# A kernel of seven chained layers on eight cores: the first mixture stage on its own table of slots, finer waits, and latent rows ahead of the stack

## The chip, the cores and the metric

The kernel runs on all 8 cores of one Trainium2 chip. Each core works on 2 of the 16 sequences (512 tokens of width 128, float32) and never speaks to another. The time is in microseconds on the device, of the slowest of the 8 cores. Engines are called as the profile calls them: PE (matrix products), DVE (vector), ACT (scalar, activation), POOL (general), SP (issues DMAs).

## The reference, cut to what matters

```python
x = x + 0.5 * _L0_ffn_ref(_layernorm(x), ...)   # mixture: softmax gate over 8 experts, kept where >= 0.1
x = x + _L0_attn_ref(_layernorm(x), ...)        # causal attention, 16 heads, keys from a 32-wide latent
x = x + 0.5 * _L0_ffn_ref(_layernorm(x), ...)   # the same mixture again
x = x + 0.5 * _L1_ffn_ref(_layernorm(x), ...)   # the two nearest of 32 prototypes, rank-16 products
x = x + _L1_attn_ref(_layernorm(x), ...)        # local windows of attention
x = x + 0.5 * _L1_ffn_ref(_layernorm(x), ...)   # prototypes again
```

The mixture: `gate = softmax(x @ gate_w + gate_b)`, masked and normalised, then `out += w[:, e] * (x @ expert_w[e] + expert_b[e])` over the 8 experts.

## The kernel before

All of x stays on the chip. Tokens stand in 4 tiles of 128 per sequence (k = 0 to 3). Every engine runs a program written out by hand; engines meet at semaphores only. Large stages (`Latent`, `Local`) run in the foreground. Smaller ones (`Moe`, `Proto`, `Weights`, `Fold`) are cut into numbered ticks, and `Side` runs the next few ticks of the same plan on each engine between foreground instructions. A tick number is only an order: on each engine the instructions stand in the order of their ticks, and each waits for what it needs.

The first stage of the launch is one such plan alone: `Moe` for sequence 0, in whose gaps `Prepare` turns and multiplies the latent stage's weights. `Prepare.tensor` and `Prepare.scalar` go through t = 0 to 65; at each t they first do the preparation group n whose `PE_AT[n]` (or `ACT_AT[n]`) is t, then the mixture's tick t. There are 11 groups: 0 and 1 turn query weights (4 transposes of 128 x 128 each), 2 and 3 turn the key and value weights (8 transposes of 32 x 32 each), 4 and 5 multiply 32 columns wide (`queries`), 6 and 7 multiply on 64 rows and 32 columns of the array (`outputs`), 8 to 10 turn prototype weights. ACT copies each group out of PSUM, and PE may write group n only when the copy of group n - 6 is done. Ahead of a group stand `WARM[n]` placeholder products (`keep_warm`, L48: identity times identity, two PE instructions each, nobody reads them).

The mixture's chain: DVE normalises, PE turns it (t = 12), ACT copies it (14), PE forms the gate's logits (16), ACT takes the exponentials (20), DVE forms the weights w (to 27), PE turns w (29), ACT copies that (31), PE adds the experts' biases (36). For each k, PE computes experts 0 to 3 into one bank (`LOW_AT`) and 4 to 7 into the other (`HIGH_AT`); DVE adds the four low ones to x (`LOW_OUT`), ACT scales the four high ones (`HIGH_OUT`), POOL sums them (`PAIR_AT`) and adds the sum to x (`ADD_AT`). The next low product waits for DVE's adds, the next high one for ACT's scaling. The four uses of `Moe` share these tables.

`Latent` begins when all four tiles of sequence 0 are added: DVE's statistics (L119 on `latent_bn`), normalisation, 16 placeholders and a transposition on PE, a copy, then three projections in the order `FIRST` = 2 (queries), 0 (the shared latent, `latS`), 1 (`lat`, used by the value product only). ACT and DVE split each projection into a high and a low part. Since the first query stack must exist at once, ACT writes its high half itself with 8 copies (L1226), DVE its low half with 8 more. The first score waits for the stack and for all three low parts (L1497, `score`).

`Proto` in its last use (`LAST`) stands alone at the end: ACT sums the squares of the normalised tokens of the four tiles, then copies their transposition out of PSUM, and PE's distance products wait for that copy.

Of the kernel before, what the change touches and what calls it, by code (L numbers as in the profile page):

```python
# [182 lines left out]


class Moe:

    TICKS = 65
    WARM = (0, 1, 5, 2)  # L190
    LOW_AT, HIGH_AT, LOW_OUT, HIGH_OUT, PAIR_AT, ADD_AT = (26, 44, 50, 59), (33, 41, 47, 55), (31, 46, 54, 61), (37, 44, 49, 55), (43, 51, 53, 59), (48, 53, 59, 64)

    def __init__(self, nc, sb, m):
        self.nc, self.m = nc, m
        self.norm = Norm(nc, sb, m, "moe")
        self.lg = sb("moe_logits", [P, NT, NE])
# [15 lines left out]
        self.mix = Chain(nc, "moe_mix_steps", 4 * NT + 1)  # L212

    def mixed(self, use, k):
# [3 lines left out]
    def vector(self, dve):  # L218
# [13 lines left out]
        def tick(use, b, t):  # L232
# [46 lines left out]
            for k in range(NT):  # L279
                if t == self.LOW_OUT[k]:  # L280
# [3 lines left out]
                elif self.LOW_OUT[k] < t < self.LOW_OUT[k] + 4:  # L284
                    add_low(use, b, k, t - self.LOW_OUT[k])
            if t == 38:
# [7 lines left out]
    def scalar(self, act):  # L294
# [15 lines left out]
        def tick(use, b, t):  # L310
# [11 lines left out]
            for k in range(NT):  # L322
                if t == self.HIGH_OUT[k]:
                    part_high(use, k, (4, 5))
                elif t == self.HIGH_OUT[k] + 1:
                    part_high(use, k, (6, 7))
        return tick

    def pool(self, pool):
# [19 lines left out]
        def tick(use, b, t):  # L349
            if t == 5:  # L350
                self.norm.pool_rstd(pool, use)
            for k in range(NT):
                if t == self.PAIR_AT[k]:
                    add_pairs(use, k)
                if t == self.ADD_AT[k]:
                    add_high(use, b, k)
        return tick

    def tensor(self, pe):
# [6 lines left out]
        def tick(use, b, t):  # L366
# [4 lines left out]
            elif t == 16:  # L371
                pe.wait_ge(norm.out.sem, norm.out.at(use))
                if use == 0:
                    pe.wait_ge(*m.first_loaded)
                nc.tensor.matmul(m.side[1][:, 0:NT * NE].rearrange("p (k e) -> p k e", e=NE), m.ident[:, :], bc(m.gate_b[:, :], 1, NT),
# [16 lines left out]
            for k in range(NT):  # L392
                if t == self.LOW_AT[k]:
                    if k:
                        pe.wait_ge(self.mix.sem, self.mixed(use, k - 1) + (k == 1))
                    else:
                        keep_warm(nc, m, m.side[0], self.WARM[use])
                    experts(k, 0, self.y_low)
                if t == self.HIGH_AT[k]:
                    if k:  # L400
# [8 lines left out]
class Proto:  # L409
# [133 lines left out]
    def scalar(self, act):  # L543
        nc, m = self.nc, self.m

        def tick(use, b, t):
            if t in (11, 12):
                act.wait_ge(self.norm.xn_done.sem, self.norm.xn_done.at(use))
                if use == self.LAST:

                    act.wait_ge(self.o.sem, self.o.at(use - 1))
                for k in ((0, 1), (2, 3))[t - 11]:
                    last = nc.scalar.activation(self.squares_out[:, k, :], self.norm.xn[:, k, :], ACT.Square,
                                                accum_out=self.x2[:, k:k + 1])
                if k == NT - 1:
                    last.then_inc(self.sq.sem, 1)
            elif t == 14:
                self.norm.scalar(act, use, self.norm_bank(use), self.xnT[:, :])
            elif t == 18:
                act.wait_ge(self.sq.sem, self.sq.at(use))  # L560
# [99 lines left out]
class Prepare:  # L660
# [4 lines left out]

    PE_AT = (18, 22, 26, 28, 28, 35, 36, 36, 49, 55, 57)
    WARM_FIRST, WARM = 24, (4, 3, 2, 0, 2, 5, 1, 4, 2, 2, 0)
    ACT_AT = (18, 21, 22, 31, 36, 36, 39, 48, 51, 59, 61)

    def __init__(self, nc, m, a, latent, weights):  # L670
# [11 lines left out]
        def carve(flat, rows, n):  # L682
# [17 lines left out]
        self.back = carve(pT, P, NPROTO).bitcast(mybir.dt.int32)  # L700
        self.first_loads = [
            (m.gate_w[:, :], a["gate_w"]),
            (m.gate_b[:, :], a["gate_b"].partition_broadcast(P)),
            (m.expert_w[:, :].rearrange("d (e o) -> d e o", o=D), a["expert_w"].rearrange("e d o -> d e o")),
        ]
# [20 lines left out]
        self.groups = len(self.transposes) + 4 + len(self.proto_transposes)  # L726
        m.first_loaded = (self.first_loaded, 16 * len(self.first_loads))
        m.prepared, m.masks_ready = (self.copied, self.groups), (self.masks_ready, 4)

# [3 lines left out]
    def sync(self, sp):  # L733
        m, a = self.m, self.a
        x_view = lambda b: a["x_in"][b].rearrange("(k p) d -> p k d", p=P)
        sp.dma_start(m.x[:, 0:NT, :], x_view(0)).then_inc(m.x_loaded[0], 16)
        for dst, src in self.first_loads:
            sp.dma_start(dst, src).then_inc(self.first_loaded, 16)
# [55 lines left out]
    def vector(self, dve, side):  # L794
        side.tick(18)
        dve.wait_ge(self.first_loaded, 16 * len(self.first_loads))
        side.finish()
        dve.wait_ge(self.masks_ready, 4)
# [295 lines left out]
class Latent:  # L1094
# [20 lines left out]
    PROLOGUE = 16  # L1115
    WARM = (16, 7)
    FIRST_STEPS, SWITCH = 8, 22
# [224 lines left out]
    def scalar(self, act, side):  # L1342
# [110 lines left out]
    def tensor(self, pe, side):  # L1453
# [29 lines left out]
        def score(u, beat):  # L1483
# [776 lines left out]
```

## Time and profile before

| | us |
|---|---|
| median of 3 runs | 465.58 |
| the 3 runs | 464.27, 465.58, 467.15 |
| the profiled execution, its own time | 463.02 |
| its span on the slowest core (6) | 461.5 |
| spans of the eight cores | 451.6 to 461.5 |
| PE busy on core 6, of the span | 389.4 (84%) |
| ACT, DVE, POOL busy | 247.9, 223.2, 162.1 |

The span is the time from the first to the last instruction of a core. "Granted clock" is the share of PE's full speed that the chip allowed it; in these profiles it is either 1.0 (2.4 GHz) or 0.5 (1.2 GHz) at any moment, and its changes fall at different moments on different cores.

### The profile page before, as it was taken

The numbers are of one execution on the slowest core, as the hardware profiler recorded it, in microseconds if no ns is written. First come the engines' busy times: TensorE is split into PE (matmuls) and PEld (weight loads), VectorE is DVE, ScalarE is ACT, GpSimd is POOL, SyncE is SP. The second block draws the span as 40 slices with busy tenths as digits, with TensorE's granted clock in tenths as the row PEclk, the third lists the DMA queues.
The fourth block names the chain that finished last, engine by engine and source line by source line (L and its number), as shares of the span: only waits on it lengthen the run. The fifth ranks groups of instructions, "written<-read, shape, count | busy, mean of one in ns | idle before, by whom it ended". The sixth has DMA issues, their size and how long they took to land. (4 is left out here: it accounts for less than half of the span.)

```text
span 461.5 us, 11443 instructions; the slowest of 8 cores (451.6 to 461.5 us)
## 1 busy us (share of the span) xinstructions
PE 389.4 (84%) x3715; PEld 291.7 (63%) x3715; DVE 223.2 (48%) x643; ACT 247.9 (54%) x892; POOL 162.1 (35%) x228
## 2 busy tenths in 40 slices
PE   6899656998898799899877739897979999989956
PEld 6885534565785667575555527556668877876835
DVE  2101544756556446865775274464543244454341
ACT  0313254788676668877781222566436665774312
POOL 5202401478645626656863010252203211241010
PEclk9765956899999899999999968995999999999987
DMA  6650001221315335312000000000000000000000
GB/s 161 143 151 1 2 0 29 64 60 36 81 42 155 92 99 185 87 42 52 3 0 1 1 1 2 1 3 2 0 2 1 4 1 1 4 1 2 1 23 24
DMA packets 20521, 18.02 MB, mean 39 GB/s; under 512 B 7536, under 2 KB 15536, under 8 KB 20208
## 3 DMA queue, kind: packets, MB, share of 16 engines
q1 hardware_dynamic: 17584, 13.10, 11.3%
q10 hardware_dynamic: 2880, 4.19, 2.8%
q8 instruction: 32, 0.52, 0.5%
q14 instruction: 25, 0.20, 0.1%
HBM read 7.32 MB, written 2.62 MB: 22 GB/s over the span
## 5 line engine op out<-in xcount | busy, mean ns | idle before, releaser
L1422 POOL TENSOR_TENSOR latent_p<-latent_p,latent_rinv 128x512 f32<-128x512 f32 (+1 forms) x96 | 83.6, 899 | 75.8 <-DVE latent_rinv L1290 75.8
L1365 ACT ACTIVATE latent_p<-bank,latent_nmax 128x128 f32<-128x128 f32 (+3 forms) x128 | 67.5, 541 | 20.7 <-DVE latent_nmax L1285 20.3
L1285 DVE TENSOR_REDUCE latent_nmax<-bank 128x1 f32<-128x384 f32 (+3 forms) x88 | 54.5, 636 | 22.0 <-PE bank L1499 21.9
L1497 PE MATMUL bank<-latent_stack,q_stack 128*128 128x128 f32 (+3 forms) x128 | 50.5, 445 | 16.9 <-ACT latent_p L1365 8.6
L1509 PE MATMUL bank<-ident,latent_p 128*128 128x128 f32 x320 | 44.3, 280 | 4.8 <-POOL latent_p L1422 3.0
L1739 POOL TENSOR_TENSOR local_p<-local_p,local_rinv 128x256 f32<-128x256 f32 x32 | 19.8, 620 | 77.7 <-DVE local_rinv L1787 77.7
L1887 ACT ACTIVATE local_p<-bank,local_nmax 128x65 f32<-128x65 f32 x128 | 38.6, 326 | 11.7 <-DVE local_nmax L1782 11.7
L1497 PEld LDWEIGHTS bank<-latent_stack,q_stack 128*128 128x128 f32 x128 | 25.5, 202 | 26.7 <-issue 26.2
L1373 ACT COPY latent_pT<-bank 128x512 f32<-128x512 f32 x56 | 32.5, 596 | 16.6 <-PE bank L1509 16.3
L1509 PEld LDWEIGHTS bank<-ident,latent_p 128*128 128x128 f32 x320 | 35.9, 144 | 7.8 <-issue 7.4
L363 PE MATMUL bank<-expert_w,moe_xnT 128*128 128x512 f32 x64 | 35.6, 655 | 2.8 <-ACT moe_wT L321 1.6
L228 DVE SCALAR_TENSOR_TENSOR x_res<-bank,moe_w,x_res 128x128 f32<-128x128 f32 x64 | 22.4, 349 | 17.8 <-PE bank L363 13.1
L2035 PE MATMUL bank<-M,local_zT 128*128 128x128 f32 x256 | 30.4, 278 | 0.0
L50 PE MATMUL bank<-ident 128*128 128x128 f32 x160 | 27.1, 331 | 3.8 <-POOL ident L760 2.8
L2035 PEld LDWEIGHTS bank<-M,local_zT 128*128 128x128 f32 x256 | 29.8, 195 | 0.0
L1499 PE MATMUL bank<-causal,identb 128*128 128x128 bf16 x128 | 29.3, 236 | 0.0
L50 PEld LDWEIGHTS bank<-ident 128*128 128x128 f32 x160 | 25.2, 240 | 6.5 <-issue 6.4
L1887 ACT ACTIVATION_READ_ACCUMULATOR local_p<-bank,local_nmax 128x1 f32 x128 | 27.9, 218 | 0.0
L1365 ACT ACTIVATION_READ_ACCUMULATOR latent_p<-bank,latent_nmax 128x1 f32 x128 | 27.6, 215 | 0.0
L1723 ACT COPY local_zT<-bank 128x512 f32<-128x512 f32 x32 | 17.4, 604 | 18.3 <-PE bank L2018 18.0
L305 ACT ACTIVATE moe_part<-bank,moe_w 128x128 f32<-128x128 f32 x64 | 18.8, 376 | 13.3 <-PE bank L363 13.3
L1522 PE MATMUL bank<-latent_pT,lat 128*32 128x128 f32 x640 | 24.6, 281 | 1.4 <-ACT latent_pT L1373 0.5
(233 smaller groups left out, 757.0 us busy)
## 6 DMA issues: line engine op xcount, KB each, us to landing
q_stack<-q_high SPq DMA_DIRECT2D x56, 64.0 KB, 2.0
q_stack<-q_low SPq DMA_DIRECT2D x56, 64.0 KB, 2.0
Wqk<-in_L_attn_w_qkv SPq DMA_DIRECT2D x2, 512.0 KB
products_per_g<-fold_buf ACTq DMA_DIRECT2D x1, 1024.0 KB, 7.2
rows_per_h<-products_per_g ACTq DMA_DIRECT2D x1, 1024.0 KB, 6.4
products_per_h<-fold_buf ACTq DMA_DIRECT2D x1, 1024.0 KB, 4.4
x_res<-in_L_attn_x_bld SPq DMA_DIRECT2D x2, 256.0 KB, 3.7
expert_w<-in_L_ffn_expert_w SPq DMA_DIRECT2D x1, 512.0 KB, 8.5
```

The lines of the kernel that those rows point to most:

```text
L50: nc.tensor.matmul(bank[:, 0:P], m.ident[:, :], m.ident[:, :], start=True, stop=True)
L363: nc.tensor.matmul(m.side[half], self.xnT[:, k * P:(k + 1) * P], m.expert_w[:, half * L:(half + 1) * L], start=True, stop=True).then_inc(s ...
L1285: nc.vector.tensor_reduce(self.nmax[:, u % 2, j0:j1], self.scored(u, beat), AX.X, ALU.max, negate=True).then_inc(self.mx.sem, 1)
L1365: nc.scalar.activation(self.p[:, u % self.PBUFS, j, 0:n], self.scored(u, beat)[:, j - j0, :], ACT.Exp, bias=self.nmax[:, u % 2, j:j + 1], ...
L1373: nc.scalar.copy(self.pT[:, u % 2, k, :], self.bank(job)).then_inc(self.back[False].sem, 1)
L1422: last = nc.gpsimd.tensor_tensor(pu, pu, bc(self.rinv[:, u % 4, j:j + 2], 2, end - start), ALU.mult)
L1497: nc.tensor.matmul(bank[:, j - j0, :], self.qS[:, (b * NG + g) % 2, j, qb * P:(qb + 1) * P], self.latS[:, b, 0:(qb + 1) * P], start=True, ...
L1499: last = nc.tensor.matmul(bank[:, j - j0, qb * P:(qb + 1) * P], m.identb[:, :], m.causal[:, :], start=False, stop=True, skip_group_check=True)
L1509: last = nc.tensor.transpose(bank[:, j * P:(j + 1) * P], self.p[:, u % self.PBUFS, j, k * P:(k + 1) * P], m.ident[:, :])
L1522: last = nc.tensor.matmul(bank[j * LD:(j + 1) * LD, 0:P], self.lat[:, b, k, :], self.pT[:, u % 2, k, j * P:(j + 1) * P], start=(k == 0), s ...
L1887: last = nc.scalar.activation(self.p[:, v % self.PBUFS, g, u % 2 * KW:(u % 2 + 1) * KW], self.scored(u)[:, g, :], ACT.Exp, bias=self.nmax[ ...
L2035: last = nc.tensor.matmul(bank[:, 0:D], self.zT[:, h, k * P:(k + 1) * P], m.M1[:, h, :], start=False, stop=(h == H - 1))
```

## The change

- `MoeHead` is a second set of the mixture's six tables, used for use 0 only (`on(use)`); uses 1 to 3 keep the old ones. One placeholder now stands ahead of the first low product.
- `Prepare` gets new tables: other places of the 11 groups, 9 placeholders at the start where 24 stood, and 31 between the groups where 25 stood. The latent stage opens with 3 placeholders where 16 stood.
- The gate's two small loads get a semaphore of their own, `gate_loaded`; the first low product waits for the expert weights.
- The first score of each sequence waits for two of the three low parts; the third is waited for by the first value product.
- ACT writes `latS` before its 8 stack copies, not after them.
- In the last prototype stage ACT sums one tile's squares, then copies the transposition, then sums the other three.

```diff
+class MoeHead:
+    LOW_AT, HIGH_AT, LOW_OUT, HIGH_OUT, PAIR_AT, ADD_AT = (27, 41, 52, 56), (34, 40, 47, 54), (29, 46, 53, 57), (34, 40, 47, 56), (41, 43, 56, 57), (57, 57, 62, 62)
 class Moe:
-    WARM = (0, 1, 5, 2)
+    WARM = (1, 1, 5, 2)
     LOW_AT, HIGH_AT, LOW_OUT, HIGH_OUT, PAIR_AT, ADD_AT = (26, 44, 50, 59), (33, 41, 47, 55), (31, 46, 54, 61), (37, 44, 49, 55), (43, 51, 53, 59), (48, 53, 59, 64)
...
                 if use == 0:
-                    pe.wait_ge(*m.first_loaded)
+                    pe.wait_ge(*m.gate_loaded)
...
                         keep_warm(nc, m, m.side[0], self.WARM[use])
+                        if use == 0:
+                            pe.wait_ge(*m.first_loaded)
                     experts(k, 0, self.y_low)
 class Proto:
...
             elif t == 14:
                 if use == self.LAST:
+                    act.wait_ge(self.norm.xn_done.sem, self.norm.xn_done.at(use))
 
                     act.wait_ge(self.o.sem, self.o.at(use - 1))
...
+                    square(use, (0,))
                 self.norm.scalar(act, use, self.norm_bank(use), self.xnT[:, :])
+                if use == self.LAST:
+                    square(use, (1, 2, 3))
 class Prepare:
-    PE_AT = (18, 22, 26, 28, 28, 35, 36, 36, 49, 55, 57)
-    WARM_FIRST, WARM = 24, (4, 3, 2, 0, 2, 5, 1, 4, 2, 2, 0)
-    ACT_AT = (18, 21, 22, 31, 36, 36, 39, 48, 51, 59, 61)
+    PE_AT = (17, 19, 21, 21, 30, 32, 33, 39, 42, 53, 61)
+    WARM_FIRST, WARM = 9, (5, 3, 4, 0, 0, 6, 8, 0, 3, 0, 2)
+    ACT_AT = (18, 27, 28, 28, 31, 36, 36, 49, 57, 58, 65)
...
     def vector(self, dve, side):
-        side.tick(18)
-        dve.wait_ge(self.first_loaded, 16 * len(self.first_loads))
         side.finish()
 class Latent:
-    WARM = (16, 7)
+    WARM = (3, 7)
...
-            if n == 2:
+            if n == 0:
                 act.wait_ge(self.high.sem, 1)
                 self.first_copies(nc.scalar.copy, self.qh, (0, 1))
...
-                pe.wait_ge(self.low.sem, self.low.at(b, len(self.FIRST)))
+                pe.wait_ge(self.low.sem, self.low.at(b, self.made(0)))
...
+                if u % self.NU == 0:
+                    pe.wait_ge(self.low.sem, self.low.at(b, self.made(1)))
```

## Rows read from the trace of the kernel before

**Rows 1.** The view of cores: span, mean granted clock of cores 5 and 6.

```profile
core 5: 459.5 us, clock 0.917
core 6: 461.5 us, clock 0.910
```

**Rows 2.** Windows, core 6: stretch, length, PE busy, PEclk, DMA share, GB/s.

```profile
27.00:43.90 16.90, 16.90 (x74) 0.50 0.12 34
```

**Rows 3.** Windows, core 0, same columns.

```profile
20.50:51.00 30.50, 25.98 (x176) 1.00 0.24 75
```

**Rows 4.** Timeline, PE, core 6: start, length, what [idle before <-releaser].

```profile
2.79 7.32 PE L50 MATMUL bank<-ident 128*128 128x128 f32 x48 [2.79 <-POOL ident L760]
...
9.96 0.60 PE L177 MATMUL bank<-ident,moe_xn 128*128 128x128 f32 x4
...
12.78 0.38 PE L375 MATMUL bank<-gate_b,ident 128*128 128x32 f32 x2 [2.22 <-ACT moe_xnT L182]
...
14.47 2.05 PE L50 MATMUL bank<-ident 128*128 128x128 f32 x8
...
16.32 1.06 PE L853 MATMUL bank<-ident,latent_p 128*128 128x128 f32 x4
```

**Rows 5.** Timeline of PE, core 0, first stage.

```profile
22.01 0.68 PE L853 MATMUL bank<-ident,latent_p 32*128 32x32 f32 x8
...
26.92 1.28 PE L50 MATMUL bank<-ident 128*128 128x128 f32 x10
...
28.13 1.97 PE L861 MATMUL bank<-latent_p 64*128 64x32 f32 x16
...
32.53 1.06 PE L870 MATMUL bank<-latent_p 64*32 64x128 f32 x16
...
35.66 2.33 PE L363 MATMUL bank<-expert_w,moe_xnT 128*128 128x512 f32 x4 [0.15 <-DVE x_res L290]
```

**Rows 6.** Timeline of ACT, core 6, first stage.

```profile
10.64 1.28 ACT L182 ACT_TABLE_LOAD   x1 [10.64 <-PE bank L177]
...
17.47 0.58 ACT L810 COPY latent_p<-bank 128x512 f32<-128x512 f32 x1 [4.95 <-PE bank L853]
```

**Rows 7.** Timeline of DVE, core 0: the statistics that open the latent stage.

```profile
45.73 0.87 DVE L119 BATCH_NORM_STATS2 latent_bn<-x_res 128x6 f32<-128x128 f32 x4 [0.76 <-POOL x_res L347]
```

**Rows 8.** Timeline of DVE, core 6: tokens, gate weights, the statistics again.

```profile
7.49 1.17 DVE L168 TENSOR_SCALAR moe_xn<-x_res,moe_mean,moe_rstd 128x128 f32<-128x128 f32 x4 [1.27 <-POOL moe_rstd L157]
...
20.61 0.19 DVE L276 SCALAR_TENSOR_TENSOR moe_w<-moe_logits,moe_small 128x32 f32<-128x32 f32 x1
...
53.24 0.87 DVE L119 BATCH_NORM_STATS2 latent_bn<-x_res 128x6 f32<-128x128 f32 x4 [0.77 <-POOL x_res L347]
```

**Rows 9.** Timeline, core 6, to the first latent score: PE, ACT, DVE.

```profile
57.67 1.09 PE L177 MATMUL bank<-ident,latent_xn 128*128 128x128 f32 x4 [2.28 <-DVE latent_xn L168]
...
71.26 0.45 PE L1497 MATMUL bank<-latent_stack,q_stack 128*128 128x128 f32 x1 [6.38 <-DVE lat L1269]
...
61.72 0.58 ACT L1353 CAST q_high<-bank 128x512 fp32r<-128x512 f32 x1 [2.28 <-PE bank L1480]
...
62.40 5.01 ACT L1226 CAST q_stack<-q_high 32x512 fp32r<-32x512 f32 x8
...
68.12 1.39 DVE L1277 TENSOR_TENSOR latent_stack<-bank,latent_stack 32x512 fp32r<-32x512 f32 x2 [1.46 <-ACT latent_stack L1353]
```

**Rows 10.** Timeline of PE, core 5: its first latent score.

```profile
66.30 0.45 PE L1497 MATMUL bank<-latent_stack,q_stack 128*128 128x128 f32 x1 [6.73 <-DVE lat L1269]
```

**Rows 11.** Timeline, core 6, last prototype stage: PE, then ACT.

```profile
437.27 0.60 PE L177 MATMUL bank<-ident,proto_xn 128*128 128x128 f32 x4
...
437.53 0.31 ACT L553 ACTIVATE proto_hwT<-proto_xn 128x128 f32<-128x128 f32 x1 [2.10 <-PE bank L619]
...
438.71 0.56 ACT L182 COPY proto_xnT<-bank 128x512 f32<-128x512 f32 x1
```

More of the change, by code:

```diff
@@ L212, in __init__, with on @@
         self.mix = Chain(nc, "moe_mix_steps", 4 * NT + 1)
+    def on(self, use):
+        return MoeHead if use == 0 else self
     def mixed(self, use, k):
@@ L279, in tick @@
             for k in range(NT):
-                if t == self.LOW_OUT[k]:
+                if t == self.on(use).LOW_OUT[k]:
                     if k == 0:
@@ L283, in tick @@
                     add_low(use, b, k, 0)
-                elif self.LOW_OUT[k] < t < self.LOW_OUT[k] + 4:
-                    add_low(use, b, k, t - self.LOW_OUT[k])
+                elif self.on(use).LOW_OUT[k] < t < self.on(use).LOW_OUT[k] + 4:
+                    add_low(use, b, k, t - self.on(use).LOW_OUT[k])
             if t == 38:
@@ L322, in tick @@
             for k in range(NT):
-                if t == self.HIGH_OUT[k]:
+                if t == self.on(use).HIGH_OUT[k]:
                     part_high(use, k, (4, 5))
-                elif t == self.HIGH_OUT[k] + 1:
+                elif t == self.on(use).HIGH_OUT[k] + 1:
                     part_high(use, k, (6, 7))
@@ L352, in tick @@
             for k in range(NT):
-                if t == self.PAIR_AT[k]:
+                if t == self.on(use).PAIR_AT[k]:
                     add_pairs(use, k)
-                if t == self.ADD_AT[k]:
+                if t == self.on(use).ADD_AT[k]:
                     add_high(use, b, k)
@@ L392, in tick @@
             for k in range(NT):
-                if t == self.LOW_AT[k]:
+                if t == self.on(use).LOW_AT[k]:
                     if k:
@@ L397, in tick @@
                         keep_warm(nc, m, m.side[0], self.WARM[use])
+                        if use == 0:
+                            pe.wait_ge(*m.first_loaded)
                     experts(k, 0, self.y_low)
-                if t == self.HIGH_AT[k]:
+                if t == self.on(use).HIGH_AT[k]:
                     if k:
@@ L544, in scalar, with square @@
         nc, m = self.nc, self.m
+        def square(use, ks):
+            for k in ks:
+                last = nc.scalar.activation(self.squares_out[:, k, :], self.norm.xn[:, k, :], ACT.Square,
+                                            accum_out=self.x2[:, k:k + 1])
+            if k == NT - 1:
+                last.then_inc(self.sq.sem, 1)
         def tick(use, b, t):
-            if t in (11, 12):
+            if t in (11, 12) and use != self.LAST:
                 act.wait_ge(self.norm.xn_done.sem, self.norm.xn_done.at(use))
+                square(use, ((0, 1), (2, 3))[t - 11])
+            elif t == 14:
                 if use == self.LAST:
+                    act.wait_ge(self.norm.xn_done.sem, self.norm.xn_done.at(use))
                     act.wait_ge(self.o.sem, self.o.at(use - 1))
[L552 to L557, printed above, removed]
+                    square(use, (0,))
                 self.norm.scalar(act, use, self.norm_bank(use), self.xnT[:, :])
+                if use == self.LAST:
+                    square(use, (1, 2, 3))
             elif t == 18:
@@ L700, in __init__ @@
         self.back = carve(pT, P, NPROTO).bitcast(mybir.dt.int32)
-        self.first_loads = [
+        self.gate_loaded = nc.alloc_semaphore("prep_gate_weights_loaded")
+        self.gate_loads = [
             (m.gate_w[:, :], a["gate_w"]),
             (m.gate_b[:, :], a["gate_b"].partition_broadcast(P)),
+        ]
+        self.first_loads = [
             (m.expert_w[:, :].rearrange("d (e o) -> d e o", o=D), a["expert_w"].rearrange("e d o -> d e o")),
@@ L727, in __init__ @@
         m.first_loaded = (self.first_loaded, 16 * len(self.first_loads))
+        m.gate_loaded = (self.gate_loaded, 16 * len(self.gate_loads))
         m.prepared, m.masks_ready = (self.copied, self.groups), (self.masks_ready, 4)
@@ L736, in sync @@
         sp.dma_start(m.x[:, 0:NT, :], x_view(0)).then_inc(m.x_loaded[0], 16)
+        for dst, src in self.gate_loads:
+            sp.dma_start(dst, src).then_inc(self.gate_loaded, 16)
         for dst, src in self.first_loads:
```

## The prediction

> **What bounds the kernel now.** I read the view of cores first, because the time is that of the slowest of eight. Core 6 is the slowest, core 5 is 2.0 us shorter [rows 1], and the whole field is 10 us wide although all run the same program. So I asked where equal programs part. The statistics that open the latent stage start at 45.73 on core 0 and at 53.24 on core 6 [rows 7, 8]: 7.5 us of difference in a stage of 50, in which nobody reads anything of another core. The windows say why. From 27.0 to 43.9 core 6 holds PE at half clock, and PE is busy all the time (16.90 of 16.90) [rows 2]; core 0 keeps the full clock from 20.5 to 51 [rows 3]. PE's order is the same. What stood ahead of the fall on core 6 was a stretch of products only 32 columns wide, a wait of half a microsecond and one pair of expert products; core 0, whose clock changes at other moments, had some of the next placeholders in it as well, and stayed up.
>
> Then I read the timelines, for what sets each step. PE is first blocked by its own 48 placeholder instructions: they run from 2.79 without a gap into the transposition of the normalised tokens at 9.96 [rows 4], while DVE had those tokens at 8.66 (7.49 + 1.17) [rows 8]. From the transposition to ACT's table load are 0.68 us (10.64), from there to the gate's products 2.14 (12.78), and their wait is put down to ACT, not to a load [rows 4, 6]. From the first-group copy on ACT (17.47) [rows 6] the weights w are ready 3.3 later (20.61 + 0.19) [rows 8]. In the second half of the stage PE's queue sets the pace up to the low product of tile 1; behind it a fixed chain (DVE's adds, then the next low product, three times) leads to the latent statistics: 45.73 - 35.66 = 10.1 us on core 0 [rows 5, 7].
>
> From the statistics to the first latent score core 6 takes 71.26 - 53.24 = 18.0 us [rows 8, 9]. It waits for the copy of `lat`, which comes last in a chain ACT cast, ACT 8 stack copies (5.01), ACT latent cast, DVE low part, DVE `lat` [rows 9]. From the first score to the end it is 461.5 - 71.26 = 390.2 on core 6 and 459.5 - 66.30 = 393.2 on core 5 [rows 1, 9, 10].
>
> The profiled execution took 463.02 (span 461.5, 1.5 around it), which is 2.6 below the median. A core that has both the worst first stage (71.3) and the worst rest (393.2) gives 71.3 + 393.2 + 1.5 = 466.0, close to the median of 465.58. So I take the sum for the median as the worst of each part.
>
> **The change, part by part. Prices.** A placeholder instruction (two per placeholder) costs 0.12 at full clock (10 from 26.92 to 28.13) [rows 5] and 0.21 at half (8 from 14.47 to 16.32) [rows 4]. Four wide transpositions: 0.45 and 0.85. Eight small ones: 0.6 [rows 5]. Queries group: 1.9; outputs group: 1.0; a pair of 512-column products: 1.0 (four instructions in 2.33, less the modelled tail) [rows 5]. At half clock I double all but the small ones.
>
> **First stage, PE's new queue.** 9 placeholders from 2.79 at half clock end at 6.6, so the transposition starts when the tokens are there, at 8.8. At full clock ACT's load starts at 9.5 and the gate at 11.6. Its 10 instructions (half clock) end at 13.7, 5 placeholders at 15.8, group 0 at 16.65. On the latest core I let the full clock come back at 20.1, as core 6's came before. 3 placeholders 17.95, group 1 18.8, 4 placeholders 20.35, groups 2 and 3 21.55, one placeholder 21.8, low 0 22.8, turn w 22.9 (w is ready: ACT copies group 0 at 17.0, plus 3.3), group 4 24.8, 6 placeholders 26.25, group 5 28.15, 8 placeholders 30.05, group 6 31.05, high 0 32.05, biases 33.05, group 7 34.05, high 1 35.05, and low 1 starts. Plus the chain of 10.1: the latent statistics start at 45.1. On a core that is back at full clock by 17.0 they start at 43.6. Against core 6 that is 8.1 us less, against core 0 0.6 to 2.1. ACT now copies groups 1 to 3 behind the exponentials and group 4 ahead of the transposed weights; both are done (by 25.5) before high 0 asks for them. POOL's sums bunch up (tile 3's pair ahead of two adds), but the last add still waits for DVE's last low adds, so nothing is late by it.
>
> That this part holds hangs on the clock: the two narrow groups 4 and 5, side by side with nothing but short placeholders before, now stand between full-width work (low 0 ahead, 6 placeholders between, 8 behind), and the half-microsecond wait for the transposed weights is gone, since other work stands in it.
>
> **Finer waits.** The gate's wait before ended with ACT's copy, not with a load [rows 4], so all three loads were there by 12.78. The gate now comes at 11.6: without a semaphore of its own it could have lost up to 1.2 us to the expert weights, with it nothing. The trace doesn't show a loss, so the semaphore only keeps the 11.6. DVE's removed wait was for the same load, before a wait that comes later: nothing.
>
> **Latent opening.** The 3 placeholders end some 4.5 us before the tokens come, where 16 left 2.3 [rows 9]. So I take half clock for the transposition and the projections on every core, which is what core 6 has (1.09 for the transposition) [rows 9], and the 18.0 us as the base. The queries' cast starts at 61.72. The latent projection is a 512-column pair behind, 1.75 us at half clock: 63.5. ACT casts it by 64.1 and then makes its 8 copies (5.03): 69.1. DVE ends its stack copies at 68.12 - 1.46 = 66.7 and the low part at 68.1. `lat` is no longer asked for. First score at 69.3 and not 71.26: -1.95. The later wait in the value product lies three steps behind and costs nothing. Opening: 16.05.
>
> **Last stage.** Four squares take 438.71 - 437.53 = 1.18, one 0.3 [rows 11]. The copy now waits for the transposition: 437.27 + 0.68 = 437.95, so -0.76. The other three squares (0.9) end 1.5 ahead of where the distances need them.
>
> Sum: 45.1 + 16.05 + 393.2 - 0.75 = 453.6, plus 1.5 around the span: **455.1 us**, -2.3% on the median.
>
> **The rivals.**
> (A) The clock falls in the first stage after all, on at least one of the eight cores. For it: on core 6 the fall cost 7.5 us by one stretch of narrow products, there are still 1.9 us of them twice, and one unlucky core is enough. Against: at no place do two narrow groups follow without wide work. The latent statistics are then back at 53.2, and only the opening and the last stage gain: 53.2 + 16.05 + 393.2 - 0.75 + 1.5 = 463.2; a short fall gives 458 to 463.
> (B) The stage holds, but the colder opening makes the half clock last longer after the first score. Core 5 already lies 3.0 us behind core 6 in the rest [rows 1, 9, 10]; as much again gives 458.1.
> (C) The other side: with fewer placeholders at the start and in the opening, the clock does not come back at all before the latent stage. At doubled prices the queue from 18.8 on reaches low 1 at 48.5, the statistics at 59: 59 + 16.05 + 393.2 - 0.75 + 1.5 = 469.0, slower by 0.7%. It decides from a first stage longer than 55.6. Against it speaks core 6, which came back at 20.1 with less wide work behind it than the new order puts there.
> The Trainium skill ("TensorE: Matmul & The Clock Gate", section "What's actually happening") says that the default state is throttled and that activity releases the throttle, which speaks against taking 15 placeholders from the start and 13 from the opening; by that rule alone the sum would be nearer (C). This trace agrees for the fall on core 6; whether the new order is active enough only the new trace shows.
> (D) The new tables do nothing: only opening and tail, 465.6 - 2.7 = 462.9; it looks like (A) in the time.
>
> **Chances.** Forecast 0.65 (own range 453 to 457.5), (A) and (D) together 0.20, (B) 0.10, (C) 0.03, below 453 0.02. The range 453 to 463 takes in (B) and most of (A). A measurement of this kernel can tell about 1% from no change, 4.7 us. Below 460.9 lie the forecast, (B) and a part of (A): faster 0.80; within 1%: 0.17; slower: 0.03.
>
> **What would show it.** Right: `latent_bn` starts between 43.5 and 45.5 on all cores, the cores lie within 2 us there, and PE's clock is 1.0 from about 20 to 43; from there 16 us to the first score on every core, held up by ACT's L1226; the copy of `proto_xnT` behind one square. Wrong: any core with a window of half clock between 21 and 43 (A), a first score behind 62.5 with the stage in time, or a rest above 394 (B). Spans that still lie 10 us apart would say that the spread had another source than the first stage.

## The result, and the profile after

The changed kernel takes **458.42 us** in the median, against 465.54 of the kernel before beside it: a ratio of 0.987, 95% interval 0.983 to 0.991. It is faster by 1.3%. One of its four runs took 486.01, in a slower state of the chip in which the cores of one die get a lower clock; the ratios here leave such runs out. The forecast was 455.1: the side and the range of 453 to 463 held, the point was 3.3 us too low, and the forecast's own narrower range, 453 to 457.5, was missed by 0.9. The profiled execution took 457.71. The sum in the prediction says 453.6 for its span, the view of cores says 456.2:

```profile
core 0: 453.8 us, clock 0.913
core 1: 456.2 us, clock 0.921
core 2: 451.9 us, clock 0.927
core 3: 454.1 us, clock 0.916
core 4: 451.2 us, clock 0.927
core 5: 453.5 us, clock 0.931
core 6: 450.6 us, clock 0.927
core 7: 451.8 us, clock 0.928
```

The field is 5.6 us wide, after 10 [rows 1], and core 6, once the slowest, is the fastest. In the first stage the times came as forecast. DVE's timeline of core 0 and then of core 6, against [rows 7, 8]:

```profile
45.34 0.87 DVE L119 BATCH_NORM_STATS2 latent_bn<-x_res 128x6 f32<-128x128 f32 x4 [0.76 <-POOL x_res L355]
...
43.63 0.87 DVE L119 BATCH_NORM_STATS2 latent_bn<-x_res 128x6 f32<-128x128 f32 x4 [0.76 <-POOL x_res L355]
```

The other six lie between these two. The windows of the slowest core, core 1 (stretch, length, busy time of PE, PEld, DVE, ACT, POOL, then PEclk, DMA share, GB/s), show where the half clock went, against [rows 2, 3]:

```profile
20.50:45.50 25.00, 22.27 (x148) 15.43 (x146) 7.07 (x21) 9.44 (x28) 6.42 (x12) 1.00 0.29 91
46.00:76.50 30.50, 20.81 (x66) 13.64 (x66) 15.85 (x53) 14.44 (x44) 5.25 (x6) 0.50 0.13 34
77.00:183.00 106.00, 95.32 (x932) 68.79 (x931) 64.82 (x157) 81.58 (x258) 64.35 (x77) 1.00 0.33 90
185.80:196.00 10.20, 9.61 (x51) 7.64 (x51) 1.66 (x4) 4.56 (x22) 4.03 (x4) 0.50 0.00 0
```

It is gone from the stretch between 20.5 and the latent statistics, on all eight cores. On this core it now stands in one unbroken stretch over the opening and the first unit, and once more for 10.2 us late in the latent stage. (On most cores of both kernels the clock also falls around 150 us, and on all of them from about 260 us on.) PE's timeline on the same core has the opening, and then the two steps around 185 us:

```profile
43.98 0.91 PE L50 MATMUL bank<-ident 128*128 128x128 f32 x6 [0.82 <-ACT AT L831]
49.37 1.09 PE L177 MATMUL bank<-ident,latent_xn 128*128 128x128 f32 x4 [4.49 <-DVE latent_xn L168]
51.28 2.04 PE L1501 MATMUL bank<-latent_xnT,Wqk 128*128 128x512 f32 x2 [0.82 <-ACT latent_xnT L182]
...
60.75 0.44 PE L1518 MATMUL bank<-latent_stack,q_stack 128*128 128x128 f32 x1 [4.18 <-ACT q_stack L1247]
...
183.43 0.48 PE L1518 MATMUL bank<-latent_stack,q_stack 128*128 128x512 f32 x1
183.75 0.23 PE L1520 MATMUL bank<-causal,identb 128*128 128x128 bf16 x1
186.39 0.44 PE L1518 MATMUL bank<-latent_stack,q_stack 128*128 128x128 f32 x1 [2.40 <-ACT latent_p L1386]
```

From `latent_bn` (44.93 on this core) to the first score are 15.8 us, where 18.0 stood [rows 8, 9], and it ends with ACT's copies into the stack, no longer with `lat`. ACT's timeline of core 1: the stack copies, the first copy of z, and the last prototype stage, against [rows 11]:

```profile
55.60 5.00 ACT L1247 CAST q_stack<-q_high 32x512 fp32r<-32x512 f32 x8
...
80.01 0.28 ACT L1403 COPY latent_zT<-bank 128x128 f32<-128x128 f32 x1
...
432.91 0.31 ACT L558 ACTIVATE proto_hwT<-proto_xn 128x128 f32<-128x128 f32 x1 [2.10 <-PE bank L636]
...
433.34 0.59 ACT L182 COPY proto_xnT<-bank 128x512 f32<-128x512 f32 x1
```

The transposed tokens are copied 0.43 us after the first square started, where it took 1.18. To see what the rest did I cut every core's trace at four points: `latent_bn`, the first score, `local_bn` (the statistics of the local stage) and the end. A unit is the work on one group of heads (eight groups over the two sequences) for 128 queries; z is its result, copied by ACT. "First unit" is from the first score to the first copy of z (here 80.01 - 60.75 = 19.3). In the table the first score is taken at its weight load, 0.03 us ahead of PE's row. The experiments come into the same table. All stretches are means over the eight cores.

| kernel | latent_bn (latest) | to first score | first unit | first score to local_bn | local_bn to end | slowest span | ratio to before (95%) |
|---|---|---|---|---|---|---|---|
| before | 49.4 (53.2) | 17.3 | 18.4 | 195.8 | 195.1 | 461.5 | 1 |
| changed | 44.6 (45.3) | 15.8 | 19.2 | 198.3 | 194.2 | 456.2 | 0.987 (0.983 to 0.991) |
| changed, again | 44.7 (45.6) | 15.8 | 19.1 | 199.7 | 194.1 | 460.3 | 0.990 (0.979 to 1.000) |
| tables only | 44.9 (45.5) | 16.6 | 18.6 | 197.6 | 194.9 | 457.1 | 0.989 (0.984 to 0.995) |
| opening only, 16 placeholders | 49.7 (50.3) | 14.3 | 18.9 | 196.5 | 195.2 | 459.4 | 0.998 (0.994 to 1.001) |
| changed, old tables | 50.8 (53.7) | 15.7 | 18.4 | 196.0 | 194.1 | 460.9 | 0.998 (0.995 to 1.002) |
| changed, 16 placeholders | 44.7 (45.5) | 13.7 | 18.1 | 197.5 | 194.4 | 452.5 | 0.978 (0.974 to 0.982) |
| changed, none in groups 5, 6 | 43.3 (44.4) | 15.8 | 19.2 | 197.9 | 194.3 | 453.2 | 0.980 (0.975 to 0.985) |
| changed, 36 and 18 | 45.0 (45.4) | 16.4 | 17.5 | 196.2 | 194.2 | 453.6 | 0.979 (0.972 to 0.986) |
| changed, 8 at unit 20 | 44.9 (45.3) | 15.8 | 19.3 | 200.3 | 194.3 | 460.3 | 0.991 (0.987 to 0.996) |
| 16, and 8 at unit 20 | 44.8 (45.5) | 13.7 | 18.3 | 199.9 | 194.4 | 457.8 | 0.987 (0.980 to 0.994) |
| changed, 4 at unit 24 | 44.9 (45.5) | 15.8 | 19.3 | 198.0 | 194.2 | 454.4 | 0.981 (0.975 to 0.987) |
| 16, and 4 at unit 24 | 44.7 (45.3) | 13.7 | 17.9 | 197.0 | 193.9 | 451.1 | 0.976 (0.971 to 0.981) |
| 22 and 18, and 4 at unit 24 | 44.5 (45.7) | 13.7 | 17.4 | 195.6 | 193.8 | 450.7 | 0.973 (0.968 to 0.977) |

Of before against changed: the stage gives 4.8 us on the mean, the opening 1.5, the end 0.9, and the stretch behind the first score takes 2.5 back. Cores 0 and 3 of the kernel before had no half clock between 20.5 and `latent_bn` and stood at 45.7 there, so about 1 us of the 4.8 is the order of the work and the rest is the clock that the other six cores had lost. What the stretch took back is what the forecast missed. Unit by unit it sits in the first unit (+0.8) and in units 21 and 22 (the time from one copy of z to the next; +1.4 on the mean; on core 1 9.87 and 7.30 us, where undisturbed cores need 5.25 and 5.52). The other 0.3 stands mostly in the two units around the first score of the fifth group, where transfers of the fold are under way.

### The profile page after: what moved, and what is told of

It reads as the page before. It is cut to its first block and busy times, and to the rows that moved or that the text cites. A ratio compares the mean times of both kernels' runs of the same rounds, so it can differ in the third digit from the quotient of the medians.

```text
span 456.2 us, 11359 instructions; the slowest of 8 cores (450.6 to 456.2 us)
## 1 busy us (share of the span) xinstructions
PE 382.6 (84%) x3673; PEld 285.7 (63%) x3673; DVE 223.4 (49%) x643; ACT 248.5 (54%) x892; POOL 161.9 (35%) x228
## 5 line engine op out<-in xcount | busy, mean ns | idle before, releaser
L1518 PE MATMUL bank<-latent_stack,q_stack 128*128 128x128 f32 (+3 forms) x128 | 53.0, 465 | 15.8 <-ACT latent_p L1386 10.0
L1530 PE MATMUL bank<-ident,latent_p 128*128 128x128 f32 x320 | 44.7, 282 | 4.8 <-POOL latent_p L1443 3.0
L1518 PEld LDWEIGHTS bank<-latent_stack,q_stack 128*128 128x128 f32 x128 | 27.3, 215 | 25.7 <-issue 25.4
L371 PE MATMUL bank<-expert_w,moe_xnT 128*128 128x512 f32 x64 | 34.3, 629 | 3.0 <-DVE x_res L236 1.5
L1520 PE MATMUL bank<-causal,identb 128*128 128x128 bf16 x128 | 30.4, 244 | 0.0
L1746 ACT COPY local_zT<-bank 128x512 f32<-128x512 f32 x32 | 17.4, 604 | 18.1 <-PE bank L2041 17.8
L2041 PE MATMUL bank<-local_pT,xwin 64*128 64x512 f32 (+1 forms) x64 | 20.4, 554 | 4.0 <-DVE local_pT L1735 4.0
L50 PE MATMUL bank<-ident 128*128 128x128 f32 x118 | 20.2, 327 | 3.6 <-POOL ident L783 2.8
```

Of the source, the lines that this page charges most:

```text
L371: nc.tensor.matmul(m.side[half], self.xnT[:, k * P:(k + 1) * P], m.expert_w[:, half * L:(half + 1) * L], start=True, stop=True).then_inc(s ...
L1518: nc.tensor.matmul(bank[:, j - j0, :], self.qS[:, (b * NG + g) % 2, j, qb * P:(qb + 1) * P], self.latS[:, b, 0:(qb + 1) * P], start=True, ...
L1520: last = nc.tensor.matmul(bank[:, j - j0, qb * P:(qb + 1) * P], m.identb[:, :], m.causal[:, :], start=False, stop=True, skip_group_check=True)
L1530: last = nc.tensor.transpose(bank[:, j * P:(j + 1) * P], self.p[:, u % self.PBUFS, j, k * P:(k + 1) * P], m.ident[:, :])
L2041: nc.tensor.matmul(z, self.xwin[k, b, w // 2, :], pT, start=True, stop=True).then_inc(self.z.sem, 1)
```

## The experiments

**One part at a time.** First the tables alone (opening and tail as before), then the opening alone on the kernel before (latent rows ahead of the stack, finer waits, 16 placeholders kept).

```diff
 # tables only, on the changed kernel (Proto's squares and the score's waits put back too)
-    WARM = (3, 7)
+    WARM = (16, 7)
...
-            if n == 0:
+            if n == 2:
                 act.wait_ge(self.high.sem, 1)
...
 # opening only, on the kernel before (with the finer waits of the score)
-            if n == 2:
+            if n == 0:
                 act.wait_ge(self.high.sem, 1)
...
```

> The changed kernel with its opening (latent rows ahead of the stack, finer waits, 3 placeholders in place of 16) and its tail put back as they were; only the first stage's tables, its gate loads and its placeholders are new. The prediction's terms: latent_bn of the first latent stage at 43.6 to 45.3 us on every core, 17.5 to 18 us from there to the first score, the copy of proto_xnT behind four squares again. Theory T1 (the first stage's gain is given back after the first score: half clock there, and eight cores that are now within 2 us of each other, whose stack transfers get in each other's way): a time of 460 to 461.5 us, ratio about 0.990, the stretch from the first score to local_bn about 2 us longer than before's mean of 195.7 us. Rival T2 (the loss comes from the new opening alone): the stretch stays at 195.7 us, and the time is 458 us or less. Rival T3 (only where the clock's falls happen to lie): no core's stretch is alike in two kernels, and the mean is within 1 us of 195.7.

> The kernel before with the opening alone: latent rows ahead of the stack and the finer waits for the first score and the first attend (16 placeholders stay). The first stage's tables are old, so latent_bn starts at 45.7 to 53.2 us, spread over 7.5 us as before. The opening is about 1.5 to 2 us shorter from latent_bn to the first score. T1: the stretch behind the first score stays at the kernel before's (193.6 to 198.5 us), so the time is 463.5 to 464.5 us, ratio about 0.996. T2 (the opening's order itself costs something later): the first unit is longer by 1 us or more and the time is 465 us or more.

Tables only: 0.989; `latent_bn` at 43.8 to 45.5 on all cores. The first stage is nearly the whole gain of the change. The stretch behind the first score is 1.8 us longer than before, as T1 said, so T2 is out; the time, 458.46, is below T1's. Opening only: 0.998, where T1 said 0.996, and not told from none by the time. The first score comes 14.3 us after `latent_bn`, 3.0 us less and not 1.5 to 2, of which 0.5 is back in the first unit and 0.2 behind it. Its first stage is the old one, and yet `latent_bn` stands at 49.3 to 50.3 on all eight cores and not at 45.7 to 53.2: how far the old stage spreads the cores differs from one execution to the next, and 53.24 isn't a fixed cost of it. Two kernels without the new tail end 194.9 and 195.2 us after `local_bn`, those with it and with nothing at unit 24 in 194.1 to 194.4: the tail is worth 0.5 to 1.1 us.

**The old tables under the new rest.**

```diff
-        return MoeHead if use == 0 else self
+        return self
...
-    PE_AT = (17, 19, 21, 21, 30, 32, 33, 39, 42, 53, 61)
-    WARM_FIRST, WARM = 9, (5, 3, 4, 0, 0, 6, 8, 0, 3, 0, 2)
...
+    PE_AT = (18, 22, 26, 28, 28, 35, 36, 36, 49, 55, 57)
+    WARM_FIRST, WARM = 24, (4, 3, 2, 0, 2, 5, 1, 4, 2, 2, 0)
...
```

> The changed kernel with the first stage put back (tables of the mixture and of the weight preparation, 24 and 0 placeholders): opening, tail and gate loads stay new. T1b (cores within 2 us of each other get in each other's way): latent_bn is spread over 7 us or more again, the stack of the sixth group (group 5) comes as early as before (score at most 5.9 us after the copy of z ahead of it), and the stretch from the first score to local_bn is near 195.7 us on the mean; time 462 to 463 us. T2 (the new order in the latent stage itself makes the sixth stack late): it is as late as in the changed kernel (6.1 to 7.5 us) though the cores are spread; the stretch is near 198 us; time 464 to 465 us.

0.998, and 0.989 times 0.998 is 0.987: the parts add up. The cores lay 4.2 us apart at `latent_bn` (49.41 to 53.66) and not the 7 I expected, so this is a weak test of cores that get in each other's way. It has the stretch of 196.0 us that T1b named, but one core of it fell to half clock at 191.5 us all the same.

**The placeholders of the opening.**

```diff
-    WARM = (3, 7)
+    WARM = (16, 7)
```

> The changed kernel with one number put back: 16 placeholders ahead of the first transposes of the latent stage in place of 3. T1a (a colder opening makes the half clock after the first score unbroken): the first unit (first score to first copy of z) goes from 19.2 us back towards 18 us on most cores, and the time is about 1 us below the changed kernel's 458.4. Rival (the 13 placeholders do nothing for the clock): the first unit stays at 19.2 us and the time within 0.5 us of 458.4.

The ratio is 0.978 (0.974 to 0.982), clear of the changed kernel's interval. The gain is larger than the 1 us expected, and most of it lies where I hadn't looked. PE's timeline of core 0, and the windows of core 0:

```profile
44.02 3.81 PE L50 MATMUL bank<-ident 128*128 128x128 f32 x32 [0.82 <-ACT AT L831]
49.41 0.63 PE L177 MATMUL bank<-ident,latent_xn 128*128 128x128 f32 x4 [1.58 <-DVE latent_xn L168]
50.86 1.10 PE L1501 MATMUL bank<-latent_xnT,Wqk 128*128 128x512 f32 x2 [0.82 <-ACT latent_xnT L182]
...
58.66 0.45 PE L1518 MATMUL bank<-latent_stack,q_stack 128*128 128x128 f32 x1 [5.03 <-DVE latent_stack L1298]
```

```profile
46.00:55.90 9.90, 5.22 (x33) 3.78 (x31) 6.24 (x27) 4.11 (x8) 2.04 (x2) 1.00 0.00 0
56.10:62.70 6.60, 4.04 (x14) 2.63 (x14) 4.33 (x11) 3.79 (x13) 0.00 (x0) 0.50 0.00 0
62.90:66.10 3.20, 2.59 (x20) 2.23 (x20) 1.78 (x5) 0.86 (x3) 0.00 (x0) 1.00 0.16 41
```

With 16 the clock stays up to 56 (54 to 57 on the others); with 3 it falls at 45.9 on core 1 (47 to 49 on the others). The transposition takes 0.63 and not 1.09, the queries 1.10 and not 2.04, and the first score comes 13.66 us after `latent_bn` on every core, where it was 15.80. The first unit is 1.0 us shorter on the mean. The half clock after the first score has a break in it again on six cores, which take 17.7 to 17.9 us; the two without a break take 19.2. In the changed kernel the only core with a break there, core 6, takes 18.1 and the others 19.2 to 19.6. Together 3.1 us for one number. So the new order of the opening is worth 2.9 us (16.56 to 13.66, both with 16), and the change's cut from 16 to 3 gave 2.1 of them back.

**Placeholders of the first stage.** The 6 and 8 ahead of groups 5 and 6 taken out.

```diff
-    WARM_FIRST, WARM = 9, (5, 3, 4, 0, 0, 6, 8, 0, 3, 0, 2)
+    WARM_FIRST, WARM = 9, (5, 3, 4, 0, 0, 0, 0, 0, 3, 0, 2)
```

> The changed kernel without the 6 and 8 placeholders of the weight preparation's groups 5 and 6 (nine ahead of the first group and all others stay). The prediction's reading: they are what keeps the clock up between the first full clock (17 to 20 us) and latent_bn. If so, some cores fall to half clock between 25 and 45 us, latent_bn starts up to 3 to 8 us later on them, and the ratio is 0.990 to 1.000. Rival (the fast cores were fast by the new tables alone, the clock stays up without placeholders): latent_bn at 43.5 to 45.5 us on all cores as in the changed kernel, and its ratio.

Neither side was right. Windows of core 0, then of core 5, and core 5's statistics:

```profile
18.50:25.00 6.50, 6.50 (x62) 5.62 (x60) 2.51 (x10) 2.36 (x9) 0.00 (x0) 1.00 0.63 231
25.30:31.90 6.60, 6.60 (x30) 3.35 (x31) 0.25 (x1) 2.02 (x7) 0.72 (x1) 0.50 0.36 103
32.10:45.00 12.90, 9.79 (x49) 5.47 (x45) 5.32 (x17) 5.91 (x18) 5.61 (x11) 1.00 0.01 2
...
18.00:44.00 26.00, 20.30 (x140) 13.61 (x139) 10.54 (x42) 11.14 (x38) 7.45 (x13) 1.00 0.32 91
```

```profile
40.45 0.87 DVE L119 BATCH_NORM_STATS2 latent_bn<-x_res 128x6 f32<-128x128 f32 x4 [0.76 <-POOL x_res L355]
```

The clock does fall, on seven of eight cores, but for 3.4 to 6.8 us and not the 16.9 of [rows 2], and the half clock costs less than the 14 placeholders did: `latent_bn` starts at 44.4 on the latest core, 0.9 earlier. Core 5, which stayed up, has 40.45. The placeholders do hold the clock, and are no bargain there. Why two cores of the kernel before fell for so much longer isn't settled by this; four others of them had two shorter falls, of 3.4 and 6.8 us, and two had none. Nor is it shown that narrow groups side by side bring the fall: no run moved them with nothing else changed.

**The half clock at 185 us.** First the changed kernel once more.

> The changed kernel itself once more, beside the next three, for a second trace and a time on the same chip. If the half clock after the sixth stack's wait (core 1 of the first trace: 2.40 us of idle TensorE ahead of the score, then 10 us of half clock, first score to local_bn 201.4 us against 196.7 to 198.9 us on the others) belongs to the kernel, it is there again on one core or more, which need not be core 1. If it belonged to that one execution, no core has it, and the slowest core's span is about 454 us. The first unit (first score to first copy of z) is 19.2 us on nearly all cores again in either case.

It is there again, on cores 0 to 4, for 3.4 to 10.2 us; the slowest, core 2, has 460.3. It belongs to the kernel, and not to one core. (The interval of its ratio is wide, 0.979 to 1.000, and nothing here rests on it.) What PE waits for is the stack of the seventh group, whose first score is unit 24's and stands while units 21 and 22 end. SP's own queue on core 1 of the changed kernel:

```profile
172.31 6.10 SPq L1471 DMA_DIRECT2D q_stack<-q_high  x8
178.50 6.03 SPq L1471 DMA_DIRECT2D q_stack<-q_low  x8
```

And SP's queue and PE of core 6 in the kernel before:

```profile
182.70 4.94 SPq L1450 DMA_DIRECT2D q_stack<-q_high  x8
187.74 5.48 SPq L1450 DMA_DIRECT2D q_stack<-q_low  x8
```

```profile
194.91 0.30 PE L1497 MATMUL bank<-latent_stack,q_stack 128*128 128x128 f32 x1 [0.53 <-ACT latent_p L1365]
```

Sixteen issues took 12.2 us and not 10.5, with no gap between them, so SP's issuing is what makes the stack late; PE idles 2.40 where it idled 0.53. The view blames ACT for the 2.40, but the exponentials that this score needs are done 0.53 us into such a gap, as the placeholders below show, which wait for the same semaphore. In the second trace, on core 2, the wait is put down to the stack itself:

```profile
189.34 0.30 PE L1518 MATMUL bank<-latent_stack,q_stack 128*128 128x128 f32 x1 [2.35 <-DMA q_stack<-q_low]
```

The extra time isn't spread over the sixteen: on core 1 fourteen of them take 0.51 to 0.58 us each and two take 1.83 and 1.76; on core 6 of the kernel before one takes 1.09 and the rest 0.51 to 0.60. The Trainium skill ("Perfetto Trace Analysis", section "What "DMA-bound" means") says that a sequencer track filled with DMA slices means a bound in the issuing and not in the moving of data; the two rows of SP agree.

Then 8 placeholders were put in the gap, with 3 and with 16 in the opening. I had counted the group wrongly and put them at unit 20.

```diff
+            if u == 20 and beat == 0:
+                pe.wait_ge(self.exp.sem, self.heads_through(pack - self.SBANKS + 1))
+                keep_warm(nc, m, bank.rearrange("p j l -> p (j l)"), 8)
             if qb == 0 and beat == 0:
```

> The changed kernel with 8 placeholders between the release of the score bank and the wait for the sixth stack (unit 20), so that TensorE has nearly 1 us of work in the gap that ended in half clock on core 1. T1 (the idle gap lets the clock fall, and that sets the slowest core): no core falls to half clock there, units 21 and 22 take 5.3 to 6.2 and 5.5 to 5.7 us on every core (9.87 and 7.30 on the changed kernel's core 1), and the time is 1.5 to 2.5 us below the changed kernel's on the same chip. Rival (the late stack costs by itself, the clock does not matter): unit 21 stays at 6 us and more on most cores and the time is within 0.7 us of the changed kernel's, or above it by up to 1 us for the 8 placeholders.

> The changed kernel with both: 16 placeholders ahead of the latent stage's first transposes in place of 3 (with them alone the first score came 13.66 us after latent_bn in place of 15.80 us, at a ratio of 0.978 to the kernel before), and the 8 placeholders at unit 20. If the two act in different places, their gains add: a ratio of 0.973 to 0.976, spans of 447 to 450 us on all cores, and no half clock at 180 to 190 us on any. If the half clock is only put off to a later wait, the ratio stays at 0.978.

Both expectations failed with the place: 1.7 us are lost where nothing was late, and four and five cores fall at 184 to 190 us as before. The 1.7 us stand in one unit, the one from the 17th to the 18th copy of z. The same lines with `u == 24` and 4 placeholders:

> The changed kernel with 4 placeholders (0.24 us each by the row of 18 in 4.26 us) between the release of the score bank and the wait for the stack at unit 24. The late stack is the one of the seventh group, whose first score is unit 24's; the wait at unit 20, where e10 and e11 had their 8 placeholders, is another one, and the stretch there got 1.7 us longer with nothing to show for it. In the two traces of the changed kernel TensorE idles 0.5 to 2.4 us here, and on one core and on five cores the time from one copy of z to the next (unit 21) rose from 5.3 to 6.7 to 9.9 us. T1 (the idle stretch lets the clock fall): units 21 and 22 at most 6.5 and 5.7 us on every core, no half clock from 183 to 200 us, and a time 1.5 to 3 us below the changed kernel's ratio of 0.987 to 0.990 (0.982 to 0.986). Rival (placeholders don't hold the clock there): half clock on one core or more again, ratio 0.987 to 0.991.

> The changed kernel with 16 placeholders ahead of the latent stage's first transposes in place of 3, and the 4 placeholders at unit 24. If the two act in different places: 13.66 us from latent_bn to the first score again, first unit 17.7 to 19.2 us, no half clock at 183 to 200 us, spans of 446 to 450 us, and a ratio of 0.970 to 0.977 to the kernel before. If the half clock at unit 24 comes all the same: spans up to 453 us and 0.978 to 0.982.

PE's timeline of core 2 of the first of the two:

```profile
183.68 0.23 PE L1523 MATMUL bank<-causal,identb 128*128 128x128 bf16 x1
184.44 1.13 PE L50 MATMUL bank<-ident 128*128 128x128 f32 x8 [0.53 <-ACT latent_p L1386]
185.43 0.30 PE L1521 MATMUL bank<-latent_stack,q_stack 128*128 128x128 f32 x1
```

No core has a half clock between 178 and 200 us. Units 21 and 22 take 6.0 to 6.1 and 5.65 on all 16 cores, as T1 said. Three traces with the placeholders at unit 24 have no fall on any of 24 cores; the ten other traces (the changed kernel twice, and all variants without them) have one on 25 of 80 cores, the kernel before on none of its 8. The ratios are 0.981, just below the band of 0.982 to 0.986, and 0.976, inside its band of 0.970 to 0.977, but their intervals overlap those without the cover (0.987, 0.978).

So it is shown that work in this gap keeps the clock up, and its weight in the median only in part. The cover has a price: unit 21 takes 6.0 us with it, where the seven cores of the changed kernel without a fall took 5.6 to 6.1 and an undisturbed core 5.25. It isn't shown that a late stack alone brings the fall. In the eleven traces without the cover, the wait ahead of unit 24's first score and the falls on the 88 cores go together like this:

| wait, us | cores | with a fall |
|---|---|---|
| 0.53 to 0.59 | 25 | 1 |
| 0.60 to 1.51 | 57 | 18 |
| 1.99 to 2.40 | 6 | 6 |

Ahead of it stands another wait, of 1.10 to 1.13 us, on every core. A longer wait makes the fall likelier, but cores fell behind 0.55 and 0.60 us, and one kept the clock behind 1.51. What else decides is open.

**Holding the clock past the first score.**

```diff
-    WARM = (3, 7)
+    WARM = (36, 7)
+    WARM_SCORE = 18
...
+        keep_warm(nc, m, self.psS[2], self.WARM_SCORE)
         for s in range(self.STEPS):
```

> The changed kernel with 36 placeholders ahead of the latent stage's first transposes and 18 more between the projections and the first score, to hold the full clock to the first score and past it. If the clock is what the first stretch lacks: opening 12.5 to 13.7 us, first unit 15.5 to 17.5 us in place of 19.2 us, no half clock from 46 to 80 us, and a ratio of 0.970 to 0.976 to the kernel before. If the placeholders themselves stand in the way of transposes and projections: opening of 15 us and more, and a ratio of 0.982 or above.

> As the one before, with 22 placeholders in place of 16 and 18 more between the projections and the first score, where TensorE idles 5.0 us. With 36 and 18 the first unit was 16.8 to 18.2 us, but latent_bn to the first score took 16.4 us, of which about 2.5 us were the 14 to 20 placeholders too many. Expected here: 13.7 to 14.2 us to the first score, first unit 16.8 to 18.2 us, ratio of 0.967 to 0.975 to the kernel before. Rival (what the full clock gives in the first unit is lost because the half clock is only put off into unit 1): the first two units together as long as with 16 placeholders, and the ratio equal to that of the run before within 0.002.

36 are too many: 16.4 us to the first score (12.5 to 13.7 were expected), so the second expectation of the first run holds for the opening, though its ratio is 0.979. With 22 PE is ready 0.25 us before the tokens. Timeline of core 5 and its window:

```profile
42.78 5.15 PE L50 MATMUL bank<-ident 128*128 128x128 f32 x44 [0.82 <-ACT AT L831]
48.18 0.63 PE L177 MATMUL bank<-ident,latent_xn 128*128 128x128 f32 x4 [0.25 <-DVE latent_xn L168]
...
52.23 4.26 PE L50 MATMUL bank<-ident 128*128 128x128 f32 x36
57.44 0.30 PE L1522 MATMUL bank<-latent_stack,q_stack 128*128 128x128 f32 x1 [0.95 <-DVE latent_stack L1299]
```

```profile
43.70:64.00 20.30, 16.68 (x124) 13.95 (x123) 13.13 (x45) 9.06 (x21) 2.04 (x2) 1.00 0.02 4
```

The first unit falls to 17.4 on the mean and the stretch behind the first score to 195.6, what it was in the kernel before. The first two units together take 22.6 us, with 16 placeholders and the cover 23.2, so the half clock isn't merely put off from the one into the other. The ratio is 0.973 (0.968 to 0.977): the best of all, 1.4% below the changed kernel's ratio. Against 16 with the cover (0.976) it isn't told apart by time.

## Why the prediction was right, and where it was not

- **First stage, 45.1 on the latest core, 43.6 on the earliest:** measured 45.3 and 43.6, spread 1.7 us, full clock from about 20 us on. Right, and rivals (A) and (C) did not come. Its reason was right as far as the placeholders hold the clock; that the stage hangs on it was too strong, since without 14 of them it is earlier still. That the new place of the narrow groups keeps the clock up stays an argument.
- **(D), the tables do nothing:** out. Alone they give 0.989.
- **Opening, 16.05:** measured 15.8, and held by the stack copies as said. I took the half clock of transposition and projections as given, because core 6 had it. It was given by the 3 placeholders: 16 bring 13.66. The term was right and hid a choice worth 2.1 us.
- **Last stage, -0.76:** right, 0.9 on the mean.
- **The rest behind the first score, 393.2 on the worst core less 0.75 for the tail, taken over unchanged:** this is the step that failed. Core 1 took 456.2 - 60.75 = 395.4 where 392.45 was assumed: 3.0 us, of which 2.6 show in the span (its first score came 0.4 earlier than the sum has it). On core 1 it is made of 6.4 us more in units 21 and 22 than on the core 5 that gave the 393.2, and 3.5 less around the fifth group's first score, where that core 5 waited 3.39 us for its stack (at 154.09) and core 1 1.13 (at 146.09). A transfer of 1 MB of the fold (`rows_per_h<-products_per_g`) is under way there on both; that it sets this wait isn't shown. So the 393.2 was itself a sum of one core's waits, and another core drew others. Another 0.7 is the median above the profiled execution (458.42 and 457.71). The range held because it had been made wide for (A) and (B), not because this term was right.
- **Rival (B), 458.1:** with a chance of 0.10 it had the time almost exactly, but only one part of its mechanism. The unbroken half clock after the colder opening is there and costs 0.8 us in the first unit. It did not foresee the fall at unit 24, which set the slowest core. A rest above 394 was its sign, and that came.
- **The rule of the Trainium skill on a throttled default** ("TensorE: Matmul & The Clock Gate", section "What's actually happening"), weighed there as speaking for (C): rows bear out its direction in the opening, where 13 placeholders fewer let the clock fall some 8 us earlier; in the first stage 9 in place of 24 at the start did no harm. The prediction said that the fall on core 6 agrees with it. That went too far: PE was busy for 16.90 of 16.90 us there [rows 2] and stayed at half clock, so busy time alone did not bring the clock back. The Trainium skill ("TensorE: Matmul & The Clock Gate", section "HAM oscillation — how this bites in real kernels") describes a loop whose tiles each start cold because TensorE waits for a DMA ahead of them. The rows at unit 24 agree in kind: waits of 1.19 and 2.35 us for `q_stack<-q_low`, and half clock right behind them. They don't agree as a rule without exception, since other cores waited up to 1.51 us there and did not fall.

Open: why SP's 16 issues take 9.8 to 12.2 us. On the mean of the cores the kernel before has 10.6, the changed one 11.3 in both traces, the one with old tables 10.3; but with 16 placeholders the cores are as close together as in the changed kernel, and it is 10.7. In the run with the opening alone the cores stood within 1.0 us at `latent_bn`, and it is 10.7 too. That cores within 2 us of each other get in each other's way is therefore argued, and these two runs speak against it. No run moved the cores apart with nothing else changed.

## What to carry to other kernels

Don't carry the rest of a span over as one number when TensorE's clock can fall in it: list the waits behind which it fell on any core, since each core draws them anew, and the slowest core is the one that drew the dearest. When placeholders are cut, price the work behind them at both clocks; put in as many as fill the wait, and no more (with 16 and with 22 the first score came after 13.7 us, with 3 after 15.8, with 36 after 16.4). Where a wait is for something that many DMAs write, look at the queue that issues them, whatever engine the profile names.

## What the hardware showed

- A gap of 1.19 us ahead of unit 24's score, with another of 1.12 us shortly before it, was followed by 10.2 us of half clock (core 2 with 16 placeholders in the opening); 4 placeholders (an estimate of 0.95 us, from 18 in 4.26) in the same place kept the full clock on 24 of 24 cores.
- PE at half clock stayed there through 16.90 us of unbroken work (core 6 of the kernel before).
- Sixteen like DMA issues (64 KB each) took 10.5 us on one core and 12.2 on another, in the same program; most took 0.6 us, and one or two up to 1.8.
- Fourteen placeholders cost 3.3 us at full clock (an estimate, by the row of 18 in 4.26), and saved less than that: on the one core that kept the clock without them `latent_bn` came 3.2 us before the earliest with them.
